# Half of a node table filled with a bias row from the chip instead of copied inside DRAM, with the residual added one stage later

### Which function is being tuned?

```python
x = _layernorm(x + two_relational_layers(x, src, dst, edge_type))   # becomes x1
h = layer_norm(x, g1, b1); q, k, v = h @ Wq + bq, h @ Wk + bk, h @ Wv + bv
...                                    # softmax over a node's edges and its own loop
agg = segment_sum(alpha * v[s_all], d_all)
agg = where(deg > 0, agg, 0)           # nodes with no incoming edge get nothing
att = agg @ Wo + bo
x = x + att                            # x2: for a node without edges this is x1 + bo
y = x + gelu(layer_norm(x, g2, b2) @ W1 + bf1) @ W2 + bf2
out = _layernorm(x1 + y)
```

### What does the change do?

The 50 transfers that copied x1 into the second half now write the output bias row there, from the 125 partitions of `bo_rows`, 8 rows from each partition. The constant row that the scatter stage's matmuls add (`att_bias`) now has the output bias as well. The scatter stage no longer adds x1: ScalarE copies the attention's output from PSUM into the second half of the scattered row, where VectorE added x1 before. The feed-forward pass adds x1 to the second half where it added the output bias. The other lines of the diff rename.

```diff
--- before.py
+++ after.py
@@ -83,7 +83,7 @@
     h1_table = nc.dram_tensor("h1_table", [N + EDGES, D], F32).ap()
     x_rows = nc.dram_tensor("x_rows", [2 * N + EDGES, D], F32).ap()
     both_table = x_rows[0:2 * N, :].rearrange("(n a) d -> n a d", a=2)
-    X1, X2 = range(2)
+    X1, ATT = range(2)
     edge_x = nc.dram_tensor("edge_x", [GE * P, GT * D], F32).ap()
     edge_dT = nc.dram_tensor("edge_dT", [GE * P, GT * D], F32).ap()
     edge_src = nc.dram_tensor("edge_src", [Q, W], U16).ap()
@@ -465,7 +465,7 @@
                     e.tensor_scalar(w_vqk[:], w_vqk[:], gcol[:, 0:1], None, ALU.mult)
                     e.tensor_scalar(w_1[:], w_1[:], gcol[:, 2:3], None, ALU.mult)
                     e.wait_ge(att_ready, 1)
-                    e.tensor_copy(att_bias[:], p_att[:, 0:D])
+                    e.tensor_tensor(att_bias[:], p_att[:, 0:D], bo_rows[:], ALU.add)
                     e.wait_ge(turned, 6)
                     e.tensor_copy(by_half(done_col[:]), columns(4))
                     e.tensor_copy(by_half(norm_col[:]), columns(6))
@@ -822,7 +822,7 @@
                 own_in = sems("own_in", HN, c)
                 dst_in = sems("dst_in", HN, c) if l else None
                 stored = sems("stored", ON, c)
-                copied = sem("copied", c)
+                filled = sem("filled", c)
                 msg_ready = sem("msg_ready", c)
                 mate_ready = sem("mate_ready", c)
                 acc_prod = sem("acc_prod", c)
@@ -845,6 +845,8 @@
                 STEPS = GE + OUT + 1
                 CHUNKS = 50
                 RUN = N // CHUNKS
+                RUN_ROWS = 8
+                assert RUN * CHUNKS == N and RUN % RUN_ROWS == 0
 
                 def at_step(n, lag):
                     return 0 <= n - lag < GE
@@ -861,7 +863,8 @@
                             e.dma_start(edges_of((h1_table, x_rows)[l], g), out_rows[:, g % ON, :, :])\
                                 .then_inc(stored[g % ON], 16)
                         if l and n < CHUNKS:
-                            e.dma_start(both_table[n * RUN:(n + 1) * RUN, X2, :], both_table[n * RUN:(n + 1) * RUN, X1, :]).then_inc(copied, 16)
+                            e.dma_start(both_table[n * RUN:(n + 1) * RUN, ATT, :].rearrange("(p a) d -> p a d", a=RUN_ROWS),
+                                        bo_rows[0:RUN // RUN_ROWS, :].unsqueeze(1).to_broadcast([RUN // RUN_ROWS, RUN_ROWS, D])).then_inc(filled, 16)
                         if at_step(n, 0):
                             g = n
                             wait(e, acc_ready, GT * (g - RN + 1))
@@ -881,7 +884,7 @@
                     for k in range(ON):
                         e.wait_ge(stored[k], 16 * len(range(k, GE, ON)))
                     if l:
-                        e.wait_ge(copied, 16 * CHUNKS)
+                        e.wait_ge(filled, 16 * CHUNKS)
 
                 @block.gpsimd
                 def _(e):
@@ -1592,6 +1595,14 @@
                                 mm = e.matmul(p_out[g % 2][:, at], attT[:, g % 2, at], w_o[:], start=False, stop=(j == GT - 1))
                             mm.then_inc(out_prod, 1)
 
+                @block.scalar
+                def _(e):
+                    for g in range(GE):
+                        e.wait_ge(out_prod, g + 1)
+                        wait(e, scattered[g % VN], scattered.after(g % VN, GT * (g // VN)))
+                        e.wait_ge(xv_in[g % VN], 16 * (g // VN + 1))
+                        e.activation(xv[:, g % VN, :, ATT, :], p_out[g % 2][:].rearrange("p (j d) -> p j d", j=GT), ACT.Copy).then_inc(row_ready, 1)
+
                 @block.vector
                 def _(e):
                     for n in range(STEPS):
@@ -1629,12 +1640,6 @@
                                                 rows[:, g % RN, :, 0:W].rearrange("p q (c i) -> p q c i", c=2),
                                                 seg_col[:, g * GT:(g + 1) * GT].rearrange("p (q c) -> p q c", q=2)
                                                 .unsqueeze(3).to_broadcast([P, 2, 2, P]), ALU.is_equal).then_inc(mate_ready, 1)
-                            if j == 3 and at_step(n, AHEAD + 3):
-                                g = n - AHEAD - 3
-                                e.wait_ge(out_prod, g + 1)
-                                e.wait_ge(xv_in[g % VN], 16 * (g // VN + 1))
-                                e.tensor_tensor(xv[:, g % VN, :, X2, :], p_out[g % 2][:].rearrange("p (j d) -> p j d", j=GT),
-                                                xv[:, g % VN, :, X1, :], ALU.add).then_inc(row_ready, 1)
 
         def ffn():
 
@@ -1793,9 +1798,9 @@
                             e.tensor_tensor(x1, p_y[g % 2][:].rearrange("p (a d) -> p a d", a=GT), x1, ALU.add).then_inc(sum_ready, 1)
                         if at_step(n, A):
                             g = n - A
-                            x2 = xs[:, g % XN, :, X2, :]
+                            x2 = xs[:, g % XN, :, ATT, :]
                             e.wait_ge(xs_loaded[g % XN], 16 * (g // XN + 1))
-                            e.tensor_tensor(x2, x2, over_rows(bo_rows), ALU.add).then_inc(x2_ready, 1)
+                            e.tensor_tensor(x2, x2, xs[:, g % XN, :, X1, :], ALU.add).then_inc(x2_ready, 1)
                         if at_step(n, A + 7):
                             g = n - A - 7
                             e.wait_ge(sum_ready, g + 1)
@@ -1808,7 +1813,7 @@
                             e.wait_ge(x2_ready, g + 1)
                             wait(e, mv_ready, g - 1)
                             for a in range(GT):
-                                ins = e.bn_stats(stats[:, g % 2, a, :], xs[:, g % XN, a, X2, :])
+                                ins = e.bn_stats(stats[:, g % 2, a, :], xs[:, g % XN, a, ATT, :])
                             ins.then_inc(stats_ready, 1)
                         if at_step(n, A + 7):
                             g = n - A - 7
@@ -1822,7 +1827,7 @@
                             e.wait_ge(rstd_ready, g + 1)
                             wait(e, n_turned, g - 1)
                             for a in range(GT):
-                                ins = e.tensor_scalar(normed[:, g % 2, a, :], xs[:, g % XN, a, X2, :], mv[:, g % 4, a, 0:1],
+                                ins = e.tensor_scalar(normed[:, g % 2, a, :], xs[:, g % XN, a, ATT, :], mv[:, g % 4, a, 0:1],
                                                       rstd[:, g % 2, a:a + 1], ALU.subtract, ALU.mult)
                             ins.then_inc(normed_ready, 1)
                         if at_step(n, A + 9):
@@ -1841,7 +1846,7 @@
                         if at_step(n, A + 3):
                             g = n - A - 3
                             x1 = xs[:, g % XN, :, X1, :]
-                            e.tensor_tensor(x1, x1, xs[:, g % XN, :, X2, :], ALU.add).then_inc(pair_ready, 1)
+                            e.tensor_tensor(x1, x1, xs[:, g % XN, :, ATT, :], ALU.add).then_inc(pair_ready, 1)
                         if at_step(n, A + 4):
                             g = n - A - 4
                             x1 = xs[:, g % XN, :, X1, :]
```

### What did one profiled run look like?

How to read it: one execution, slowest core, us unless ns; L and a number is a source line. 1 busy time by engine, 2 the same in 40 slices (tenths; PEclk the granted TensorE clock), 3 DMA queues, 4 the chain that set the end, 5 groups by cost and what they waited for, 6 DMA issues and landing times. The chain is left out here.

```text
span 2508.8 us, 49421 instructions
## 1 busy us (share of the span) xinstructions
PE 2071.3 (83%) x14363; PEld 1693.4 (67%) x14363; DVE 1929.7 (77%) x7755; ACT 1330.0 (53%) x3166; POOL 1224.8 (49%) x1416
## 2 busy tenths in 40 slices
PE   3777777679997777669997079993899999999998
PEld 2555555479996677647775069992677777777776
DVE  4999999978885777768997957772877777777774
ACT  1899999923332444568885000000465665656565
POOL 2764444167746776277760037775433333333332
PEclk9999999989998899979998589996899999999999
DMA  3888888676648999745551045662333333333321
GB/s 90 259 255 244 242 246 242 192 204 198 201 147 243 302 299 284 222 148 162 160 160 42 10 126 179 203 209 91 129 103 107 108 102 114 102 113 103 107 100 51
DMA packets 354022, 413.95 MB, mean 165 GB/s; under 512 B 51578, under 2 KB 235278, under 8 KB 353754
## 3 DMA queue, kind: packets, MB, share of 16 engines
q1 hardware_dynamic: 316186, 340.50, 42.7%
q0 software_dynamic: 34496, 69.37, 10.8%
q10 hardware_dynamic: 3072, 0.92, 0.2%
HBM read 264.11 MB, written 179.90 MB: 177 GB/s over the span
## 5 line engine op out<-in xcount | busy, mean ns | idle before, releaser
L1746 PEld LDWEIGHTS p_y<-w,g_T 128*128 128x128 f32 x3136 | 365.4, 192 | 46.4 <-issue 24.2
L1746 PE MATMUL p_y<-w,g_T 128*128 128x128 f32 x3136 | 365.8, 275 | 0.0
L1764 ACT ACTIVATE nT<-p_n 128x512 f32<-128x512 f32 x98 | 58.5, 597 | 561.6 <-PE p_n L1754 561.6
L1739 PE MATMUL p_f<-nT,w 128*128 128x512 f32 x784 | 354.7, 595 | 0.0
L1729 POOL TENSOR_TENSOR rstd<-var,minus_half 128x4 f32<-128x4 f32 x98 | 113.2, 1155 | 450.7 <-ACT res L1777 450.5
L548 POOL DMA_INDIRECT x_dst<-in_x_dram,idx x196 | 192.0, 980 | 227.1 <-DMA edge_x<-x_dst 145.4
L1771 ACT ACTIVATE g_T<-p_f,bf 128x512 f32<-128x512 f32 x392 | 267.1, 682 | 31.8 <-PE p_f L1739 31.7
L902 POOL DMA_INDIRECT h_src<-h_table,idx x196 | 187.9, 959 | 107.1 <-issue 55.2
L1131 POOL DMA_INDIRECT x_src<-x_rows,idx x196 | 184.9, 944 | 110.7 <-issue 53.7
L1739 PEld LDWEIGHTS p_f<-nT,w 128*128 128x128 f32 x784 | 142.2, 191 | 141.9 <-issue 141.9
L1550 POOL DMA_INDIRECT x_rows<-xv,idx x196 | 197.0, 1005 | 77.5 <-issue 56.4
(11 more groups left out here) (309 smaller groups left out, 5616.3 us busy)
## 6 DMA issues: line engine op xcount, KB each, us to landing
xs<-x_rows SPq DMA_DIRECT2D x98, 512.0 KB, 3.6
x_in<-in_x_dram SPq DMA_DIRECT2D x98, 256.0 KB, 4.0
h_table<-h_rows SPq DMA_DIRECT2D x98, 256.0 KB
x_rows<-x_in SPq DMA_DIRECT2D x98, 256.0 KB, 2.7
out_dram<-res SPq DMA_DIRECT2D x98, 256.0 KB, 2.1
x_rows<-x_rows SPq DMA_DIRECT2D x50, 500.0 KB
edge_x<-x_dst SPq DMA_DIRECT2D x98, 128.0 KB, 3.1
h_own<-edge_x SPq DMA_DIRECT2D x49, 256.0 KB, 4.7
```

What stands on the lines that cost most here:

```text
L1739: e.matmul(p_f[ch][:], w_1[:, ch * P:(ch + 1) * P], nT[:, g % 2, :], start=True, stop=True).then_inc(f_prod, 1)
L1746: mm = e.matmul(p_y[g % 2][:, a * D:(a + 1) * D], g_T[:, g % 2, ch, a * P:(a + 1) * P], w_2[:, ch, :], start=(ch == 0), stop=(ch == FCH - 1))
```

### What were the times without the change?

| | before |
|---|---|
| time, median of 3 runs | 2505.7 us (2505.18 to 2508.22) |
| profiled execution: its time | 2510.5 us |
| profiled execution: span | 2508.8 us |
| PE / DVE / ACT / POOL busy | 2071.3 / 1929.7 / 1330.0 / 1224.8 us |
| transfers: moved, mean rate | 413.95 MB, 165 GB/s |
| HBM read, written | 264.11, 179.90 MB |
| first to last of the 50 copies issued | 762.1 to 1035.6 us |
| first to last scatter issued | 1486.0 to 1741.4 us |

### Faster or slower?

Slower: a run takes 4.6% more time than it did.

| | before | after |
|---|---|---|
| time, median of 8 runs each | 2507.8 us | 2624.3 us |
| ratio, 95% interval | | 1.0462 (1.0447 to 1.0477) |
| profiled execution: its span | 2508.8 us | 2626.4 us |

The account below looks back on a forecast made before the run. Transfers were taken to bound the second layer, with equal shares deciding which engines carry them. 2505.7 + 140 (fill on five engines) - 5 (scatter stage), feed-forward pass 0, gave 2640 us; range 2575 to 2710.

Parts of the forecast that it names:

- What bounds the stage: Second graph layer: transfers bind, q1 and q0 holding 97% of sixteen engines' time over 255 us, 5.67 us a group.
- Nothing leaves the load: Second layer: each 500 KB copy becomes a 500 KB store, again 1,000 packets of 512 B.
- Which engines carry it: Second layer: equal shares decide; the copy's 1,000 rows divide by 10, the fill's 125 partitions only by 5.
- The size: Second layer: the fill on five engines costs 115 to 174 us more for 49 groups; 140 us taken.
- the estimate at the old overlap: Second layer: with packets overlapping by 1.15 as before, 360 us in place of 255, 115 us more for 49 groups.
- The price of the source: Second layer: packets of 512 B cost some 27 ns, the same for the fill as for the copy.
- The scatter stage: Scatter stage: ScalarE copies at once, bringing the first scatter and the chain behind it some 5 us forward.
- The feed-forward pass: Feed-forward pass: one addition is swapped for another of the same size, 0 us.
- Its rival: Second layer: fill on all sixteen engines, or cheaper packets from the chip; period towards 5.1 us, about 2480 us; faster 0.08.
- The other form of that rival: Second layer: packets from the chip cost clearly less than those read from DRAM, about 2480 us in all; faster 0.08.

### Why was the prediction right?

**The main cause.** The loss comes from the number of DMA engines that carry the 50 big transfers of the second layer. The copy's first dimension, 1,000 rows, divides by 10; the fill's, 125 partitions, only by 5. The whole run has 250 packets under 512 B fewer with the change, 51,328 in place of 51,578, which is one packet less for each of five engines in each of 50 transfers; ten engines carried a copy and five carry a fill. With nothing but the length of the copy inside DRAM changed from 1,000 to 995 rows (five again, no fill) the kernel took 2617.7 us against 2509.8 us, and the second layer, from its first such transfer to the first gather of the next stage, 412.4 us against 306.2 us; the full change took it to 429.0 us. With the copies in 1,008 rows, on sixteen engines, the kernel took 2485.4 us, and with the fill from 128 partitions, again on sixteen, 2472.2 us, faster than before the change. The small packets give the number of engines; how busy each one was is not seen, as the shares are means over sixteen.

**What bounds the stage.** The prediction said that transfers bound the second layer, at 5.67 us for each group of 512 edges and 97% of sixteen engines' time. Right: with the load dealt to sixteen engines a copy of the same bytes shortened the layer by 24.9 us with no other edit. But the 97% were no sign of it by themselves: with the load dealt evenly the shares add to 103%, and with the fill on five engines to 68%. What bound the stage there were the engines that carried most.

**Nothing leaves the load.** It said that copying 500 KB inside DRAM and storing 500 KB from the chip are the same work for the DMA engines, 1,000 packets of 512 B. Right in bytes and, but for the 250 small ones, in packets: the profile of the whole program has 413.95 MB moved both times, and only the reads of HBM fall, from 264.11 to 238.51 MB:

```profile
HBM read 238.51 MB, written 179.90 MB: 159 GB/s over the span
```

Those 25.6 MB read less bought nothing that could be seen: on five engines the layer was 16.6 us longer with the fill than with the copy of 995 rows, which reads them.

**Which engines carry it.** It read from the first 40 us that a load of 97 rows occupied one engine in sixteen while a store of 98 rows spread widely, and concluded that a transfer is dealt out in equal shares. The Trainium skill, "DMA: Bandwidth & Descriptors", section "Why a DMA increments its semaphore by 16 and not by 1", has it as the largest number up to 16 that divides the outer dimension of both access patterns; the traces agree, with 51,338, 51,578 and 51,878 packets under 512 B for copies of 995, 1,000 and 1,008 rows, exactly as 5, 10 and 16 engines for a transfer make them, and with layers of 412.4, 306.2 and 281.3 us.

**The size.** It priced 27 ns for a packet of 512 B, let packets overlap by 1.15 as they did before, and got 8.0 us for a group; the trace has 7.98 us. (Before, 294 us of packet time on each of ten engines passed in 255 us.) It worked out 115 us more with that overlap and 174 us without, and took 140; the layer grew by 122.8 us. So this term was 17.2 us too large, which covers the gap of 16 us between the forecast 2640 us and the measured 2624.3 us, and the estimate at the old overlap was the better one. That 8.0 meets 7.98 is in part luck: with the copy itself on five engines the transfers were issued only 7.71 us apart and the layer grew by 106.2 us, and the other 16.6 us came from the fill's source, which the sum had at nothing.

**The price of the source.** The prediction gave the fill's packets the same price as the copy's. That step was off: on five engines the fill's layer is 16.6 us longer than the copy's (429.0 against 412.4), on ten, from 100 partitions, 13.9 us longer (320.1 against 306.2), and on sixteen, from 128, 7.4 us shorter (273.9 against 281.3), a difference that the spread of the runs does not bear out. Where the rows come from few partitions the price is high: 1,024 rows on sixteen engines from 16 partitions took 2582.0 us, from 128 partitions 2472.2 us. The Trainium skill, "SBUF — State Buffer", section "Door 1: The DMA port swizzle (why `[64,N]` ≈ `[32,N]`)", says that partitions 0 to 15 reach 4 of 16 DMA ports; the layer's growth from 273.9 to 385.5 us is in line with that, while no run shows a port. What makes the spread fills of five and ten engines dearer than the copy stays open.

**The scatter stage.** It said that ScalarE, with nothing else to do there, would move the first scatter some 5 us forward, and the chain of scatters behind it as a whole, since GpSimd issues one each 1.3 us from the first to the last. Right: the first scatter starts 2.63 us after the beginning of its product's matmuls in place of 7.34 us, 4.7 us sooner, and the scatters take 255.3 us from first to last against 255.4. From the end of the second layer to the first scatter the three kernels with VectorE's addition took 417.3 to 417.7 us and the five with ScalarE's copy 410.5 to 413.0 us. Taking an addition from VectorE as such gave nothing: it is busy 106 of 180 us there where it was 127, while PE is busy for all 180 both times:

```profile
core 0: us, PE busy (x) PEld busy (x) DVE busy (x) ACT busy (x) POOL busy (x), PEclk, DMA share, GB/s
1500.00:1680.00 180.00, 180.00 (x1485) 167.51 (x1484) 127.01 (x289) 0.00 (x0) 138.12 (x138) 1.00 0.63 194
```

for the kernel before, and for the changed kernel:

```profile
core 0: us, PE busy (x) PEld busy (x) DVE busy (x) ACT busy (x) POOL busy (x), PEclk, DMA share, GB/s
1620.00:1800.00 180.00, 180.00 (x1482) 167.28 (x1482) 106.06 (x255) 21.50 (x36) 138.14 (x138) 1.00 0.65 198
```

**The feed-forward pass.** One addition for another of the same size, priced 0: the time from the last scatter to the end went from 767.4 to 768.1 us.

**The other side.** Its rival, a fill on all sixteen engines at about 2480 us, did not happen in this change, but it is what the fill of 128 partitions gives: 2472.2 us. The other form of that rival, packets from the chip that cost less than those read from DRAM, did not hold on five engines, where the fill's layer is 16.6 us longer than the copy's.

### What carries over to other kernels?

Before a transfer is moved to another source or cut in another way, take the outer dimension of both its sides and look for the largest divisor up to 16: 125, 995 or 97 rows leave most DMA engines without a part of that transfer, 128 or 1,008 use all. The number of packets under 512 B tells which it was, as it grows by one for each engine that takes part. A mean DMA share that falls while everything waits longer for transfers is a sign of it in a profile. In this kernel bytes saved in DRAM bought nothing while five engines set the time, and a source on the chip was best read from all 128 partitions.

### What did the runs show of the hardware that was not expected?

- A store of constant rows from few partitions is slow even with all engines on it: 64 rows from each of 16 partitions in place of 8 from each of 128 made the layer 385.5 us long, from 273.9 us.
- With fills on ten engines the gathers of the software queue took 75 to 81 us of packet time for each MB, against 58 before and 55 with the fill on sixteen engines from 128 partitions.
- The summed shares of the queues reached 103 to 105% of sixteen engines with the transfers on all of them; a share near 100% in this view is no proof that an engine has nothing left.
- The granted clock of PE in the second layer (780 to 1000 us) was 0.84 of 2.4 GHz, a mean over stretches at 1.2 and at 2.4 GHz, with the fill on five engines, where PE is busy 139 of 220 us, against 0.93 before and 0.98 with the fill on sixteen, where it is busy 188 of 220 us. Whether the lower clock added to the layer's time is not shown.
- Each engine that carries a part of a transfer on the hardware queue adds one small packet: the eight kernels differ in packets under 512 B by exactly that, -250, -240, 0, +284 and +300.
- The first copies on ten engines put one increment on their semaphore 1.2 us after the issue, ahead of their data, and ten more at its end; the first copy on sixteen put sixteen and none early.
